# Turning x in the middle of the even step, first latents finished on VectorE, output products in pairs

### What is the reference?

```python
q_latent = layernorm(h @ q_a_w.T, q_a_ln_w, q_a_ln_b)        # 192 wide
kv_latent, k_rope = split(h @ kv_a_w.T)                      # 64 + 64
q = [q_latent @ q_b_w.T, rope(q_latent @ q_rope_w.T)]        # 16 heads
k = [k_nope, rope(k_rope)];  k_nope, v = split(layernorm(kv_latent) @ kv_b_w.T)
x = x + softmax(q @ k.T * scale) @ v @ o_w.T
x = x + (silu(h @ gate_w.T) * (h @ up_w.T)) @ down_w.T       # gate_w, up_w, down_w: splines
x = x + ((h @ W_in_x.T @ conv_w.T) * D * silu(h @ W_in_z.T)) @ W_out.T
x = x + (silu(h @ gate_w.T) * (h @ up_w.T)) @ down_w.T       # the same splines
```

### What does the change do?

On TensorE, the turn of x for the batch element after next (`turn_x`) moves within step s == 4 from the end to just behind the key scores; ScalarE and VectorE split it in that step, no longer in s == 5. Output products of two groups stand together in every fourth step, behind the values, with a fourth buffer `usum`. The turns of the spline units stand ahead of the late key scores of their step. The output product of group 30 moves from the end of attention behind the second up product of the first chunk. At the start, VectorE makes the first normalised query latents with two fused operations each, where GpSimd did scale and shift; in exchange GpSimd makes the low parts of the first rope weights.

```diff
--- before.py
+++ after.py
@@ -54,7 +54,7 @@
 LAST = NB * PAIRS
 GROUPS = LAST // 2
 SPARE = KVL - 1
-USUMS = 3
+USUMS = 4
 
 
 class Step:
@@ -212,6 +212,7 @@
         wv_scaled, wv_less, wv_folded = sem("wv_scaled"), sem("wv_less"), sem("wv_folded")
         wqr_hi, wv_loaded, x1_chain = sem("wqr_hi"), sem("wv_loaded"), sem("x1_chain")
         wqr_lo = [sem(f"wqr_lo_{g}") for g in range(2)]
+        first_zq = sem("first_zq")
         xpow_done, consts_set = sem("xpow_done"), sem("consts_set")
 
         s1_full, max_done = sem("s1_full"), sem("max_done")
@@ -374,7 +375,10 @@
                 last.then_inc(f_full, 1)
 
             def turn_q(t, dj, bank=F):
-                t.need(pe, z_done, 2, 2 * dj + 2)
+                if t.b + dj == 0:
+                    pe.wait_ge(first_zq, 2)
+                else:
+                    t.need(pe, z_done, 2, 2 * dj + 2)
                 t.need(pe, f_lo, 5, 5 * dj + (4 if bank is F else 3))
                 if bank is U:
                     pe.wait_ge(conv_kept, 2)
@@ -392,7 +396,7 @@
                     t.need(pe, f_lo, 5, 5 * (dq // 8) + (5 if dq else 4))
                 if t.b == 0 and dq in (0, 4):
                     pe.wait_ge(wq_lo, 2 * (dq // 4) + 2)
-                    pe.wait_ge(wqr_lo[dq // 4], dq // 4 + 1)
+                    pe.wait_ge(wqr_lo[dq // 4], 2)
                 if dq >= LEAD or t.b > 0:
                     t.need(pe, rope_mul, 8, dq)
                     t.need(pe, qnope_done, 8, dq)
@@ -498,10 +502,16 @@
                     join_output(3)
                 if s == 2 and 1 <= b < NB - 1:
                     turn_q(t, 1)
+                if s == 4 and b + 2 < NB:
+                    turn_x(t, 2)
                 if n % 2 == 0 and 0 <= n // 2 - 1 < GROUPS:
                     values(n // 2 - 1)
-                if n % 2 == 0 and 0 <= (n - 6) // 2:
+                if n % 4 == 0 and n >= 8:
+                    output((n - 8) // 2)
                     output((n - 6) // 2)
+                if n < LAST:
+                    for u in units_at(n):
+                        turn_unit(u)
                 if 0 < n < LAST and (n % 2 == 1 or n >= LAST - 4):
                     key_scores(n, 0)
                     key_scores(n, 1)
@@ -515,8 +525,6 @@
                     join_conv(n - 1)
                 if 3 <= n <= PAIRS // 2 + 1:
                     join_output(n - 3)
-                if s == 4 and b + 2 < NB:
-                    turn_x(t, 2)
                 if s == 1 and 1 <= b < NB - 1:
                     turn_k(t, 1)
                 if s == 5 and b + 2 < NB:
@@ -525,10 +533,8 @@
                     latents(t, 2, 1)
                 if n == LAST:
                     turn_mx(Step(0, 0), 0)
-                for u in units_at(n):
-                    turn_unit(u)
-                if n == LAST:
-                    output(GROUPS - 2)
+                    for u in units_at(n):
+                        turn_unit(u)
 
 
             def turn_mx(t, gc):
@@ -587,7 +593,10 @@
                         pe.wait_ge(sw_lo, 12)
                     t.need(pe, h_done, nf, m - 1)
                     inner(t, j, Wb_, mUP[:, j % 2, :], up_full)
-                    if first and j == 2:
+                    if first and j < 2:
+                        if j == 1:
+                            output(GROUPS - 2)
+                    elif first and j == 2:
                         output(GROUPS - 1)
                     elif first and j == 3:
                         pe.wait_ge(u_copied, GROUPS)
@@ -641,6 +650,8 @@
             def x_norm(t, dj):
                 t.need(act, xrstd_done, 1, dj + 1)
                 t.need(act, z_done, 2, 2 * dj)
+                if t.b + dj == 1:
+                    act.wait_ge(first_zq, 2)
                 for i in range(TT):
                     last = act.activation(xn[:, i, :], X[:, bass.ds((t.b + dj) * TT * HID + i * HID, HID)], ACT.Identity,
                                           bias=nbias[:, i:i + 1], scale=rstd[:, i:i + 1])
@@ -798,8 +809,6 @@
                     rows(b - 1, s // 2)
                 if b + 1 < NB and s >= 2:
                     load_tap(b + 1, s - 2)
-                if s == 5 and b + 2 < NB:
-                    split_x(t, 2)
                 if n + LEAD < LAST:
                     q_nope(t, s + LEAD)
                 if n == PAIRS // 2 + 2:
@@ -815,6 +824,8 @@
                     exps(n, 1)
                 if s == 2 and 1 <= b < NB - 1:
                     split_q(t, 1)
+                if s == 4 and b + 2 < NB:
+                    split_x(t, 2)
                 if n % 2 == 0 and 0 <= n // 2 - 1 < GROUPS:
                     u_copy(n // 2 - 1)
                 if 0 < n < LAST and (n % 2 == 1 or n >= LAST - 4):
@@ -949,6 +960,20 @@
                                   bank[:, QL + KVL:QL + P].rearrange("p (z e) -> p z e", z=2)[:, ::-1, :],
                                   sinT[:, i, :].rearrange("p (z e) -> p z e", z=2), ALU.mult).then_inc(f_lo, 1)
 
+            def first_z_norm(i, bank):
+
+                dve.wait_ge(zrstd_done, i + 1)
+                dve.scalar_tensor_tensor(ztmp[:, i, :], bank[:, 0:QL], zmv[:, i, 0, 0:1], lnws[:, 0:QL],
+                                         ALU.subtract, ALU.mult).then_inc(zscaled, 1)
+                dve.tensor_scalar(zkn[:, 0, i, 0:SPARE], bank[:, QL:QL + SPARE], zmv[:, i, 1, 0:1], zrstd[:, i, 1:2],
+                                  ALU.subtract, ALU.mult)
+                dve.tensor_tensor(krtmp2[:, i, :].rearrange("p (z e) -> p z e", z=2),
+                                  bank[:, QL + KVL:QL + P].rearrange("p (z e) -> p z e", z=2)[:, ::-1, :],
+                                  sinT[:, i, :].rearrange("p (z e) -> p z e", z=2), ALU.mult).then_inc(f_lo, 1)
+                dve.wait_ge(zscaled, i + 1)
+                dve.scalar_tensor_tensor(zq[:, i, :], ztmp[:, i, :], zrstd[:, i, 0:1], lnbs[:, 0:QL],
+                                         ALU.mult, ALU.add).then_inc(first_zq, 1)
+
             def split_k(t, dj, later=0):
                 t.need(dve, f_hi, 3, 3 * dj + 2 + later)
                 par = (t.b + dj) % 2
@@ -968,14 +993,6 @@
                 minus((Wq1[1], Wq2l)[part][rows, heads, 0:KVL],
                       ps[rows, JB[g][part], :].rearrange("p (h c) -> p h c", c=KVL),
                       (Wq1[0], Wq2s)[part][rows, heads, 0:KVL]).then_inc(wq_lo, 1)
-
-            def query_weights_rope():
-
-                heads = slice(0, HG)
-                dve.wait_ge(wqr_hi, 1)
-                dve.wait_ge(z_done, 2)
-                minus(Wq1[1][:, heads, KVL:P], wqr1_s[:, heads, :], Wq1[0][:, heads, KVL:P])
-                minus(Wq2l[0:QK2, heads, KVL:P], wqr2_s[0:QK2, heads, :], Wq2s[0:QK2, heads, KVL:P]).then_inc(wqr_lo[0], 1)
 
             def values_weights():
 
@@ -1051,8 +1068,6 @@
                     split_x(t, 1)
                 if n + LEAD < LAST:
                     rope(t, s + LEAD)
-                if s == 5 and more:
-                    split_x(t, 2)
                 if s == 6 and more:
                     z_stats(t, 2, 0)
                 if n + 2 < LAST:
@@ -1068,6 +1083,8 @@
                     x_aggregate(t, 2)
                 if s == 2 and 1 <= b < NB - 1:
                     split_q(t, 1)
+                if s == 4 and more:
+                    split_x(t, 2)
                 if s == 5 and 1 <= b:
                     residual(b - 1)
                 if n == 1:
@@ -1205,13 +1222,13 @@
             x_stats(t0, 1)
             x_aggregate(t0, 1)
             dve.wait_ge(first_loaded, 16 * 2)
+            dve.wait_ge(ln_loaded, 32)
             z_stats(t0, 0, 0)
             z_stats(t0, 0, 1, S1B)
-            z_norm(t0, 0, 0)
-            z_norm(t0, 0, 1, S1B)
+            first_z_norm(0, F)
+            first_z_norm(1, S1B)
             query_weights(0, 0)
             query_weights(0, 1)
-            query_weights_rope()
             split_q(t0, 0, ST0, 1)
             split_k(t0, 0, 1)
             dve.wait_ge(cs_loaded, 16)
@@ -1246,6 +1263,11 @@
                 pool.tensor_tensor(zkn[:, (t.b + dj) % 3, i, KVL:P], krtmp[:, i, :], krtmp2[:, i, :], ALU.add)
                 t.need(pool, zscaled, 2, 2 * dj + i + 1)
                 pool.tensor_tensor(zq[:, i, :], ztmp[:, i, :], lnbs[:, 0:QL], ALU.add).then_inc(z_done, 1)
+
+            def first_key_rope(i):
+
+                pool.wait_ge(f_lo, 2 + i)
+                pool.tensor_tensor(zkn[:, 0, i, KVL:P], krtmp[:, i, :], krtmp2[:, i, :], ALU.add).then_inc(z_done, 1)
 
             def rope_sum(t, dq):
                 t.need(pool, rope_mul, 8, dq + 1)
@@ -1274,13 +1296,13 @@
                 pool.wait_ge(wk_less, g + 1)
                 pool.memset(wk_s[:, heads, SPARE], 0.0).then_inc(wk_folded, 1)
 
-            def query_weights_rope(part):
-
-                heads = slice(HG, 2 * HG)
-                pool.wait_ge(wqr_hi, 2)
+            def query_weights_rope(g, part):
+
+                heads = slice(g * HG, (g + 1) * HG)
```

(13 more changed lines are left out.)

### What does the profiler show before the change?

How to read it: one execution, slowest core, us unless ns; L and a number is a source line. 1 busy time by engine, 2 the same in 40 slices (tenths; PEclk the granted TensorE clock), 3 DMA queues, 4 the chain that set the end, 5 groups by cost and what they waited for, 6 DMA issues and landing times.

```text
span 747.3 us, 12626 instructions
## 1 busy us (share of the span) xinstructions
PE 725.6 (97%) x4260; PEld 596.7 (80%) x4260; DVE 479.1 (64%) x840; ACT 366.1 (49%) x698; POOL 278.3 (37%) x250
## 2 busy tenths in 40 slices
PE   8799999999999999999999999999999999999997
PEld 8656777768768777777767888888888888888886
DVE  4787786878787797777967353534766653535333
ACT  3547576675757677577764232323233333323221
POOL 6675677676766767675821000000000000000000
PEclk9999999999999999999999999999999999999999
DMA  9443233333333323233221000000000000000000
GB/s 287 137 129 98 61 90 83 86 86 76 99 66 82 93 67 84 66 101 78 54 65 65 8 1 1 0 0 1 1 1 0 1 1 1 29 0 28 1 28 29
DMA packets 57080, 40.80 MB, mean 55 GB/s; under 512 B 33216, under 2 KB 46400, under 8 KB 56896
## 3 DMA queue, kind: packets, MB, share of 16 engines
q1 hardware_dynamic: 43584, 25.00, 13.6%
q10 hardware_dynamic: 13440, 15.09, 6.5%
HBM read 26.16 MB, written 2.23 MB: 38 GB/s over the span
## 4 chain that ended last, share of the span: by engine, by line
PE 88%; DVE 5%; DMA 2%; issue 2%; SPq 1%; ACT 1%; POOL 1%; DVEq 0%; ACTq 0%
PE ps L83 21%; PE ps L84 21%; PE ps L85 20%; PE ps L460 7%; PE ps L443 7%; PE ps L415 4%; PE ps L299 2%; PE ps L403 2%; PE ps L402 2%; DMA X<-in_x 1%; DVE Qt L1009 1%; PE ps L348 1%; DVE xnm L1125 1%; DVE negmax L990 1%; DVE QT_lo L894 0%
## 5 line engine op out<-in xcount | busy, mean ns | idle before, releaser
L1141 DVE SCALAR_TENSOR_TENSOR htmp<-ps,silu 128x512 f32<-128x512 f32 x64 | 44.3, 692 | 136.0 <-PE ps L85 125.1
L1345 POOL TENSOR_TENSOR mrstd<-mvare,half 128x4 f32<-128x4 f32 x12 | 16.0, 1331 | 262.1 <-DVE mvare L1118 262.0
L639 ACT ACTIVATE H_hi<-htmp 128x512 fp32r<-128x512 f32 x80 | 50.6, 632 | 127.6 <-DVE htmp L1141 127.6
L990 DVE TENSOR_REDUCE negmax<-ps 128x4 fp32r<-128x1024 f32 x64 | 78.0, 1219 | 48.2 <-PE ps L415 47.7
L853 ACT ACTIVATE silu<-ps 128x512 f32<-128x512 f32 x80 | 47.8, 598 | 100.8 <-PE ps L85 100.8
L1255 POOL TENSOR_TENSOR Qt<-Qt,turned 128x512 f32<-128x512 f32 x64 | 85.0, 1328 | 29.9 <-issue 24.5
L1306 POOL TENSOR_TENSOR rows_s<-rows_s,sprod 128x768 f32<-128x768 f32 x40 | 75.6, 1890 | 23.5 <-DMA turned<-Qt 17.8
L688 ACT ACTIVATE E<-ps 128x512 f32<-128x512 f32 x128 | 73.2, 592 | 13.7 <-PE ps L85 6.5
L1009 DVE TENSOR_TENSOR Qt<-ps,cs_s 64x1024 f32<-64x1024 f32 x63 | 77.4, 1228 | 2.9 <-PE ps L403 1.0
L85 PE MATMUL ps<-Wd_hi,H_lo 128*128 128x256 f32 x256 | 72.4, 283 | 0.0
L84 PE MATMUL ps<-Wd_lo,H_hi 128*128 128x256 f32 x256 | 72.4, 283 | 0.0
(11 more groups left out here) (165 smaller groups left out, 1855.4 us busy)
## 6 DMA issues: line engine op xcount, KB each, us to landing
rB<-rdram SPq DMA_DIRECT2D x64, 128.0 KB, 3.0
turned<-Qt SPq DMA_DIRECT2D x126, 64.0 KB, 2.0
basis_s<-in_basis ACTq DMA_DIRECT2D x42, 128.0 KB, 2.3
Wn<-rows_s ACTq DMA_DIRECT2D x24, 128.0 KB, 2.1
QT_hi<-negmax SPq DMA_DIRECT2D x128, 1.0 KB, 2.0
wo_s<-in_wo ACTq DMA_DIRECT2D x4, 512.0 KB, 4.1
out_x<-X SPq DMA_DIRECT2D x4, 512.0 KB, 2.9
wqb_s<-in_wqb SPq DMA_DIRECT2D x2, 768.0 KB, 9.1
```

What stands on the lines that cost most here:

```text
L639: return act.activation(dst, src, ACT.Copy, **kw)
L990: dve.tensor_reduce(negmax[:, n % 2, :, :], ps[:, 0:2, :].rearrange("p i (j k) -> p i j k", k=SEQ), AX.X, ALU.max, negate=True).then_inc(m ...
```

### How fast was the old version?

| | us |
|---|---|
| median of 3 runs (lowest, highest) | 748.43 (747.89, 749.58) |
| the profiled execution, its own time | 749.27 |
| its span in the profile | 747.3 |
| busy: TensorE matmul | 725.6 (97%) |
| busy: VectorE | 479.1 (64%) |
| busy: ScalarE | 366.1 (49%) |
| busy: GpSimd | 278.3 (37%) |

### Did it help?

Run time went up by 2.1%.

The changed kernel takes 764.85 us (median of 4 runs, 763.37 to 768.03) against 748.24 us: a ratio of 1.0209, interval 1.0186 to 1.0232, 16.6 us slower. The forecast was 745.2 us. The profiled execution took 768.03 us, the highest of the four, with a span of 766.2 us against 747.3 us.

The account below looks back on a forecast made before the run. The prediction took TensorE to bound the attention stage and everything behind it. Its terms, -4.8 - 0.1 + 2.2 - 0.5 = -3.2 us, gave 745.2 us, range 742.6 to 748.0.

Parts of the forecast that it names:

- fourth term: Attention, two output products together every four steps: no work less, -0.5 us for fewer joints, an estimate.
- The rival: Third quarter of each batch element: VectorE falls behind, TensorE waits 0.8 us in each of eight, 751.6 us; slower given 0.04.
- The turn of x: Latents' product in attention: x ready long before, -4.2 us of waits and about -0.6 us more, -4.8 us.
- I take all six: Latents' product: all six waits for the second part of x go, -4.2 us.
- The 0.6 us for a matmul stream that no longer drains: At the latents' product: about -0.6 us beyond the waits, as TensorE's matmuls run on without draining.
- The first latents: Start of the kernel: of the 1.8 us wait for zq only 0.1 us is taken back.
- The end of attention: End of attention: +4.1 us of new waits, less 1.3 us for usum and about 0.6 us, +2.2 us.
- The 1.3 us wait for the normalised sums: End of attention: the usum wait goes, as that output product moves behind the first inner products, -1.3 us.
- the 0.6 us from fewer changes between kinds of matmul: End of attention: about 0.6 us taken off for fewer changes between kinds of matmul.

### Why the forecast of 745.2 us was wrong

**Main cause.** The pairs of output products were taken as a gain of 0.5 us for fewer joints, and they cost 15 us. Put alone into the kernel before they bring 749.0 us to 764.0 us; taken alone out of the changed kernel they bring 764.85 us to 750.24 us. No work was added. An even step that lost its output product is 1.6 us shorter for TensorE, while VectorE and GpSimd need as long as ever in it. In s == 6 the statistics and the norm of the next latents end 3.2 us behind the start of the values product; with an output product TensorE comes 3.5 us behind it and doesn't wait, without one 1.9 us behind it and waits 1.3 us, in five of six batch elements (0.5 us in the first), 7.1 us in all. The trace before already had these numbers: the values product starts at 122.17, VectorE is done at 125.38, and the latents product starts at 125.68, 0.3 us of slack in a step from which 1.6 us were taken. The 1.6 us saved there come back in the long step, so the wait is a pure loss. With zero matmuls as long as one output product put into the shortened steps, 23 us of work cost only 4.6 us: the idle time was there to be filled, and the pair itself, which stayed, is not what is dear. The step of the forecast that failed is its fourth term, "no work less, -0.5 us for fewer joints": the runs show +15.0 us in its place.

**No joints were saved either.** No run shows the 0.5 us. Near the end of attention, where the steps have nothing else in them, a step with two products is 1.73 us longer (8.38 us from row scores to row scores in the kernel with filler, where nothing waits there, against 6.65 us before) and one with none 1.65 us shorter (5.00 us).

**The rival was seen and made too small.** The forecast named as the strongest way to the other side that VectorE falls behind in the steps without an output product, in the third quarter of each batch element (s == 4 and 5), with 0.8 us in eight steps, 6.4 us. That quarter does lose about as much as was said: in s == 4, two steps behind the shortened s == 2, the row scores wait 0.2 us for the maxima (in five batch elements) and the query product 0.5 us (in six), some 4 us. What was left out is the last quarter, with the 7.1 us for kr in s == 6. With the pairs alone, one batch element takes 46.28 us from latents product to latents product (117.65 to 163.93) where it took 43.88 us (118.03 to 161.89); of these 2.40 us, 1.33 + 0.23 + 0.49 are the three waits, and the rest is overlap between matmuls that a pause breaks off.

**What "issue" hides here.** The profile marks as issue a wait for which it shows no releaser. With the pairs alone such waits grow by 5.0 us: ahead of query products from 0.5 to 3.5 us, ahead of key scores from 2.6 to 4.6 us. The first share can be read from the trace. In the changed kernel:

```profile
108.45 1.23 DVE L1026 TENSOR_TENSOR Qt<-ps,cs_s 64x1024 f32<-64x1024 f32 x1
109.78 0.36 PE L83 MATMUL ps<-ql_hi,Wq_hi 128*128 128x256 f32 x1 [0.49 <-issue]
```

The query product waits by its program for VectorE's rope multiplication of the pair whose bank it takes over. In all six batch elements, in both kernels with unfilled pairs, it starts 0.1 us after that multiplication ends (here 109.68 us). So these 3 us, too, are VectorE's chain in a step that TensorE reaches too early.

The second share is less sure. In the changed kernel a key-score product starts at 362.13 after 1.16 us so marked. It needs the row maxima that SyncE began to copy at 358.36, and in that stretch such a copy took up to 3.1 us to land where the median is 2.0 us. Landing times of these copies from 356 to 363 us (least, median, most):

```profile
DMA to landing us min/median/max: 1.9/2.3/3.1
```

That copy's second half was issued at about 358.95, and 358.95 + 3.1 is 362.05. The times fit, and no run took the copy away, so this share (2.0 us of the 15) is shown to belong to the short steps, since the filler removes it, but its releaser is argued.

**The turn of x: mechanism right, size half.** Forecast -4.8 us, alone it is worth -2.3 us (746.73 against 749.01 us). The forecast took all six waits for the split x, 4.2 us, but only five lie in the steps that the change touches, 3.7 us; the sixth, 0.6 us, is that of the first batch element's latents at 10.87 us, ahead of attention. The five went. TensorE now waits once 0.7 us for ScalarE's norm of x, which it reaches sooner, and 0.4 us for kr, and waits marked issue grow by 1.6 us, the cause of which stays open. "I take all six" was the mis-sized term. The 0.6 us for a matmul stream that no longer drains fits the busy time of TensorE, which fell by 0.5 us (725.6 to 725.1 us).

**The first latents: small, as forecast.** Forecast -0.1 us. With this and the turn of x the kernel runs at 745.83 us, with the turn alone at 746.73 us; intervals 0.9920 to 0.9961 and 0.9950 to 0.9980 of the kernel before, which overlap, so no gain is settled. The first turn starts 1.5 us earlier in the trace after, at 18.50 where it was 20.02, but the statistics ahead of it also start 1.3 us earlier, at 12.74 where it was 14.00, so the chain itself is only 0.3 us shorter. The kernel with the pairs alone, whose start is unchanged, has the turn at 18.16 and no wait for zq either: the missing wait is no sign of a gain.

**The end of attention: mechanism right, cost doubled.** Forecast +2.2 us. Putting the end back took 750.24 us to 745.83 us, 4.4 us, and 3.6 us between the two traces. The waits were those forecast: 1.5 us each for the low parts of the spline weights, 0.7 us for the exponentials. The 1.3 us wait for the normalised sums went as forecast. What neither difference shows is the 0.6 us from fewer changes between kinds of matmul.

The parts add up: -2.3, -0.9, +4.4 and +15.0 make +16.2 us, against 16.6 us measured. The first three were measured with single output products, so the sum says that the pairs cost the same with the other changes and without them.

### What carries over to other kernels?

In a loop that is software-pipelined over several engines, the distance between two products is slack for the other engines, even where the bounding engine is 97% busy. Before work is moved from one step to another, list for the step that gets shorter what the next product there waits for, and when that ends counted from the step's start; if it is later than the shorter step, the difference is lost in every turn, and the longer step gives nothing back. Look at the steps behind it as well: here 0.7 us a batch element were lost two steps after the shortened one, where TensorE had caught up with VectorE. Total busy time of the waiting engine (VectorE: 64% of the span) says nothing about this.

### What did the runs show of the hardware?

In the profiled execution of the changed kernel TensorE's granted clock fell for a moment in the first steps. Windows of 2 us there (busy us of each engine, clock in the column before the last two):

```profile
34.00:36.00 2.00, 0.00 (x0) 0.00 (x0) 1.97 (x3) 1.59 (x3) 2.00 (x2) 1.00 0.40 94
36.00:38.00 2.00, 0.70 (x3) 0.73 (x4) 1.74 (x2) 0.00 (x0) 0.86 (x1) 0.69 0.53 169
38.00:40.00 2.00, 2.00 (x12) 2.00 (x11) 0.19 (x1) 0.19 (x1) 0.22 (x1) 0.50 0.28 66
40.00:42.00 2.00, 1.39 (x10) 1.19 (x10) 1.97 (x2) 1.07 (x2) 2.00 (x2) 0.95 0.02 4
```

TensorE did nothing from 34 to 36 us and little to 38 us, waiting 3.4 us for VectorE's rope product, and the clock then stood at 0.50 of full speed, 1.2 GHz, for some 3 us before it came back to 2.4 GHz. The Trainium skill, "TensorE: Matmul & The Clock Gate", Part 1, says that there are just these two levels and that idleness leads to the lower; the trace agrees. The two kernels with the same start and single output products had no such pause in their profiled executions (1.6 us there), so it is not shown to belong to the change; it may be why this execution is 3 us above the median of its kernel.

The copies of the row maxima, 1 KB each, took 1.9 us at the least and 2.0 us in the median, whatever the kernel, and 3.3 to 5.2 us at the most: a distance of one odd step (3.07 us from 126.74 to 129.81 in the kernel before) covers the median and not the tail. The Trainium skill, "DMA: Bandwidth & Descriptors", section "Anatomy of one DMA", puts the fixed cost of a transfer at about 2.0 us on GpSimd's path; these copies are issued by SyncE and agree with it.
